# Macaron block on one core: moving a routed group ahead of four shared blocks, and one gather ahead of the last scatter

### What is the reference?

```python
x = x + 0.5 * ffn(layernorm(x))     # 8 experts, top 2, plus one shared expert, hidden 512
x = x + attention(layernorm(x))     # 16 heads, all four weights 128 x 128
x = x + 0.5 * ffn(layernorm(x))     # same weights as the first
...
def ffn(xf):
    logits = xf @ gate_w + gate_b
    top_w, top_i = top_k(logits, 2)
    gw = softmax(top_w)
    combine = (gw[:, :, None] * one_hot(top_i, 8)).sum(axis=1)
    out = 0
    for e in range(8):
        h = gelu(xf @ w1[e] + b1[e])
        out = out + combine[:, e:e+1] * (h @ w2[e] + b2[e])
    return out + gelu(xf @ ws1 + bs1) @ ws2 + bs2
```

### Which lines change?

Group 3's 20 routed blocks stand directly behind the eight shared blocks of stage 1 (they are blocks 60 to 79, and were 64 to 83), and the four shared blocks of stage 2 stand behind them (blocks 80 to 83, were 60 to 63). The first gather of stage 4 (chunk 0) is sent ahead of the last scatter (chunk 7). The last combines begin up to 11 half steps earlier, and two stores with them.

```diff
-ORDER = (("S", 0, 0, 8), ("R", 0), ("R", 1), ("R", 2), ("S", 1, 0, 8), ("S", 2, 0, 4), ("R", 3), ("R", 4),
+ORDER = (("S", 0, 0, 8), ("R", 0), ("R", 1), ("R", 2), ("S", 1, 0, 8), ("R", 3), ("S", 2, 0, 4), ("R", 4),
          ("R", 5), ("S", 2, 4, 8), ("S", 3, 0, 8))
...
-START = ((-12, -8, 0, 4), (10, 18, 26, 34), (49, 63, 75, 87), (112, 124, 136, 148), (186, 193, 201, 209), (217, 224, 231, 238))
+START = ((-12, -8, 0, 4), (10, 18, 26, 34), (49, 63, 75, 87), (112, 124, 136, 148), (175, 189, 197, 204), (212, 219, 227, 234))
...
-STORE_AT = ((196, 203, 222, 226), (230, 234, 240, 246))
...
+STORE_AT = ((181, 196, 222, 226), (230, 234, 240, 246))
...
-         ("g", 3, 2), ("f", 3, 0), ("g", 3, 3), ("f", 3, 1), ("f", 3, 2), ("f", 3, 3), ("g", 4, 0), ("g", 4, 1), ("g", 4, 2),
-         ("g", 4, 3), ("g", 5, 0), ("g", 5, 1), ("g", 5, 2), ("g", 5, 3))
...
+         ("f", 3, 1), ("f", 3, 2), ("g", 4, 0), ("f", 3, 3), ("g", 4, 1), ("g", 4, 2), ("g", 4, 3),
+         ("g", 5, 0), ("g", 5, 1), ("g", 5, 2), ("g", 5, 3))
```

More of the change, by code:

```diff
@@ L63 @@
 BIAS_AT = -10
-STORE_AT = ((196, 203, 222, 226), (230, 234, 240, 246))
-SENDS = (("f", 0, 0), ("f", 0, 1), ("f", 0, 2), ("f", 0, 3), ("f", 1, 0), ("f", 1, 1), ("f", 1, 2), ("g", 2, 0), ("f", 1, 3),
[3 rows of a table removed]
+STORE_AT = ((181, 196, 222, 226), (230, 234, 240, 246))
+SENDS = (("f", 0, 0), ("f", 0, 1), ("f", 0, 2), ("f", 0, 3), ("f", 1, 0), ("f", 1, 1), ("f", 1, 2),
[4 rows of a table added]
 def macaron_block(nc, x, wq, wk, wv, wo, gate_w, gate_b, w1, b1, w2, b2, ws1, bs1, ws2, bs2, out):
```

### What did one profiled run look like?

How to read it: one execution, slowest core, us unless ns; L and a number is a source line. 1 busy time by engine, 2 the same in 40 slices (tenths; PEclk the granted TensorE clock), 3 DMA queues, 4 the chain that set the end, 5 groups by cost and what they waited for, 6 DMA issues and landing times.

```text
span 891.2 us, 29056 instructions
## 1 busy us (share of the span) xinstructions
PE 810.8 (91%) x9578; PEld 712.5 (80%) x9578; DVE 685.4 (77%) x2142; ACT 547.6 (61%) x1256; POOL 541.2 (61%) x543
## 2 busy tenths in 40 slices
PE   2568979999999998999999999979999999999994
PEld 2346679999998898989776889868998899997774
DVE  6796887787866968787799798986876646667885
ACT  3555458776676767676545576755767666666441
POOL 3574745667774577333678755762060777777775
PEclk9988889999999999999999999998999999999998
DMA  7952545668647544525453444453445567896542
GB/s 224 270 132 74 157 110 124 146 170 178 148 138 147 129 118 104 130 69 139 107 116 112 97 106 123 119 120 75 85 140 127 142 150 153 184 186 139 144 115 86
DMA packets 232793, 118.89 MB, mean 133 GB/s; under 512 B 141583, under 2 KB 223310, under 8 KB 232654
## 3 DMA queue, kind: packets, MB, share of 16 engines
q1 hardware_dynamic: 216270, 83.44, 38.9%
q0 software_dynamic: 16384, 33.59, 15.5%
HBM read 25.99 MB, written 59.51 MB: 96 GB/s over the span
## 4 chain that ended last, share of the span: by engine, by line
PE 69%; DVE 14%; ACT 7%; issue 4%; POOL 3%; DMA 1%; ACTq 0%; POOLq 0%; SPq 0%; DVEq 0%
PE hps L665 10%; PE hps L667 9%; PE hps L666 9%; PE yps L688 9%; PE yps L689 9%; PE yps L690 9%; ACT xn L770 4%; PE c L633 3%; PE c L600 3%; DVE gl L1119 3%; POOL yg L550 3%; PE yps L680 2%; ACT g L806 2%; PE c L593 2%; DVE st L900 2%
## 5 line engine op out<-in xcount | busy, mean ns | idle before, releaser
L806 ACT ACTIVATE g<-hps,b1t 128x256 f32<-128x256 f32 (+1 forms) x832 | 351.1, 519 | 122.7 <-PE hps L667 120.9
L536 POOL DMA_INDIRECT slots_in<-xhl,idx x256 | 267.3, 1044 | 249.6 <-DVE idx L980 143.8
L1119 DVE TENSOR_TENSOR gl<-g 128x512 bf16<-128x512 f32 x480 | 314.5, 691 | 106.8 <-ACT g L806 100.6
L688 PE MATMUL yps<-w2h,g 128*128 (+1 forms) x1920 | 330.0, 220 | 2.2 <-DVE gl L1119 2.2
L689 PE MATMUL yps<-w2l,g 128*128 (+1 forms) x1920 | 329.5, 220 | 0.0
L690 PE MATMUL yps<-w2h,gl 128*128 (+1 forms) x1920 | 329.4, 220 | 0.0
L550 POOL DMA_INDIRECT yg<-slots_out,gix x256 | 265.1, 1036 | 91.3 <-issue 76.8
L665 PE MATMUL hps<-xT,w1h 128*128 128x256 bf16 (+1 forms) x832 | 246.7, 296 | 8.6 <-DMA xT<-slots_in 5.1
L666 PE MATMUL hps<-xT,w1h 128*128 128x256 bf16 (+1 forms) x832 | 246.5, 296 | 0.0
L667 PE MATMUL hps<-xT,w1l 128*128 128x256 bf16 (+1 forms) x832 | 246.4, 296 | 0.0
L688 PEld LDWEIGHTS yps<-w2h,g 128*128 128x128 bf16 x1920 | 188.5, 98 | 7.8 <-DVE gl L1119 2.8
(11 more groups left out here) (140 smaller groups left out, 664.1 us busy)
## 6 DMA issues: line engine op xcount, KB each, us to landing
slots_out<-yout SPq DMA_DIRECT2D x88, 256.0 KB
slots_in<-xhl SPq DMA_DIRECT2D x16, 512.0 KB
slots_in<-zero SPq DMA_DIRECT2D x54, 128.0 KB, 5.9
X<-in_L_attn_x_dram SPq DMA_DIRECT2D x8, 512.0 KB, 6.1
wst<-in_L_ffn_w_dram SPq DMA_DIRECT2D x16, 256.0 KB, 4.1
slots_in<-xhl,idx POOLq DMA_INDIRECT x256
yg<-slots_out,gix POOLq DMA_INDIRECT x256
out_dram<-X SPq DMA_DIRECT2D x32, 128.0 KB
```

Of the source, the lines that this page charges most:

```text
L536: pool.indirect_dma_start(xbuf[:, :], bass.IndirectOffsetOnAxis(idx[:, f % 2, a:a + 1], 0), xhl[:, f % 2, a % TILES, :], None).then_inc(sc ...
L688: pe.matmul(bank[:, t, :], gh, at_expert(w2h, e, cols), start=False, stop=False)
L806: last = act.activation(g32[:, n % 2, j, own], hps[j][:, own], ACT.Gelu, bias=b1t[:, bass.ds(e * HC + j, 1)])
L1119: dve.tensor_tensor(gl[:, g, j, :], g32[:, g, j, :], top_half(g32[:, g, j, :]), ALU.subtract).then_inc(lo_done, 1)
```

### What were the times without the change?

| | before |
|---|---|
| time, median of three runs | 896.58 us |
| the profiled execution's own time | 892.88 us |
| its span | 891.2 us |
| TensorE matmuls busy | 810.8 us (91%) |
| VectorE busy | 685.4 us (77%) |
| ScalarE busy | 547.6 us (61%) |
| GpSimd busy | 541.2 us (61%) |
| chain that ended last | PE 69%, DVE 14%, ACT 7%, issue 4%, POOL 3% |

### What was expected?

TensorE, busy 91%, was taken to bound the kernel almost everywhere, GpSimd only the last microseconds. 896.6 - 7 + 13 - 2 + 2.5 gave about 903 us, 8 in 10 between 896.5 and 909.

### Did it help?

About level: a run takes 0.43% more time than it did.

The kernel after took 896.50 us, the median of 18 runs (893.71 to 905.40), beside 893.76 us for the kernel before in 18 runs that include the first three (887.36 to 897.22). The two medians lie 2.7 us apart. The ratio is 1.0043, with a 95% interval of 1.0024 to 1.0063: slower by about 3.8 us, or 0.4%.

What follows compares the result with a forecast made beforehand.

Steps and rivals of the forecast that it cites:

- what is absorbed: Behind TensorE's wait at block 60: small TensorE waits there absorb about 2 us of it.
- the clock: After TensorE's pause at block 60: the granted clock may fall, costing 2 to 3 us, entered as 2.5.
- The main cause: Group 3's opening: block 60, now routed, starts near 491 us, and TensorE stands for about 13 us.
- Why the scatter is late: Before group 3: chunk 3's scatter can't start before 459.33 us, as chunk 4's gather ahead waits until 438.57.
- The gain at the end: Kernel's end: one gather moves ahead of chunk 7's scatter, the end hangs on the last shared add, 7 us less.
- The base: Whole kernel: the time before the change, 896.6 us, to which the forecast's terms were added.
- The rival: Between 560 and 680 us: later TensorE waits (11 us idle) mostly vanish, ending near 893 us; chance of faster 0.11.

### Why was the prediction right in its sign and its mechanism, and wrong in its size?

The kernel after is 0.4% slower (ratio 1.0024 to 1.0063), about 3.8 us; its median was 896.50 us. The prediction had 903 us, slower by 6.4 us or 0.7%, with a range whose lower edge is 896.5. The step that failed is the one on what follows behind TensorE's wait: -2 us for what is absorbed and +2.5 us for the clock, a net loss of 0.5 us. The repeated runs leave a net gain there of about 3.7 us, which is 14.6 us of wait less 7.1 us at the end less the 3.8 us measured. In the two traces the gain is 4.1 us.

- **The main cause, predicted.** Moving group 3's blocks four places forward takes away work that hid the scatter and load of its last rows. TensorE stands for 14.60 us in one piece at group 3's first block, from 482.46 to 497.06 us. With two of the four shared blocks put back in front of the group, and all else of the change kept, the kernel took 885.10 us in place of 896.50, and the wait was gone. That is the cause of the slowdown.
- **Its size.** The prediction had 13 us; its own parts add up to 12.5: 7.5 us from the time that TensorE reaches the first block to the end of the scatter, 2 us to land and 3 us to load. It was 14.60 in the kernel after, in the same parts 8.6, 1.8 and 4.3 us, and 13.50 with the new block order alone.
- **Why the scatter is late.** The prediction said that it couldn't start before chunk 4's gather ahead of it was through. That is so, but it is the smaller part. Its indices were ready only at 459.78 us, 5.3 us before it started; its own run of 26 us does most. Putting it in front of that gather could save at most 5.3 of 14.6 us. That was not tried.
- **The gain at the end, predicted.** One of the eight gathers that followed chunk 7's scatter without a break moved into a gap of GpSimd, and the end passed from the last combine (7.06 us behind the last shared add) to the last shared add. The prediction had 7 us. With the new block order alone, the gap stayed 21.03 us, the last combine ended the kernel 7.7 us behind the last shared add, and the time was 904.61 us, ratio 1.0125. Starts, stores and gather together therefore give 0.8%, about 7 us.
- **What was absorbed: 3.6 us in the traces, and not 2.** From step 56 (chunk 4's first combine) to the last shared add, before and after; the first number is the length, PE the busy time of TensorE:

```profile
sum 409.99, PE 394.26 PEld 350.21 DVE 309.54 ACT 250.03 POOL 259.00; mean PE 78.85 PEld 70.04 DVE 61.91 ACT 50.01 POOL 51.80
```

```profile
sum 420.52, PE 393.77 PEld 349.75 DVE 315.14 ACT 250.34 POOL 261.61; mean PE 78.75 PEld 69.95 DVE 63.03 ACT 50.07 POOL 52.32
```

  The stretch grows by 10.5 us (409.99 to 420.52), 4.1 less than the wait. TensorE's idle time is the length less PE: 15.73 us before and 26.75 after, of which 14.60 are the new wait. All other idle time thus fell from 15.73 to 12.15, by 3.6 us. The first part of it is this wait in the kernel before:

```profile
482.77 0.23 PE L688 MATMUL yps<-w2h,g 128*128 128x128 bf16 x1 [1.92 <-DVE gl L1119]
```

  It is gone in the kernel after, where VectorE makes this operand while TensorE stands. That is the 2 us of the prediction. The other 1.7 us are made up of small waits later on: 0.7 in the stretch shown next and 0.9 behind it.
- **The clock: a gain of 0.5 us in the traces, and not a loss of 2.5.** TensorE's busy time is 0.5 us shorter after (394.26 to 393.77). The lower clock right behind the pause did cost 1.3 us (0.50 over 2.6 us), so that by chunk 6's combine, at 570.03 us, 14.2 us of delay were there. But in one later stretch of the same work, from chunk 7's first combine to chunk 6's next scatter, the kernel after had the higher clock. The rows of this stretch before, after, and with two shared blocks in front:

```profile
603.84:645.14 41.30, 39.23 (x449) 37.09 (x448) 30.72 (x118) 25.87 (x63) 4.31 (x5) 0.91 0.39 80
```

```profile
622.15:661.33 39.18, 37.76 (x443) 35.35 (x441) 30.73 (x118) 25.71 (x63) 4.80 (x5) 0.95 0.32 84
```

```profile
605.15:642.83 37.68, 36.26 (x450) 34.49 (x448) 30.75 (x118) 25.65 (x63) 3.84 (x4) 0.99 0.34 87
```

  The second number is the length, the next TensorE's busy time, the one behind the counts the granted clock. The stretch takes 41.30 us at a clock of 0.91, 39.18 at 0.95 and 37.68 at 0.99; with the block order alone, which has the long wait too, it takes 37.64 us at 0.99, and with three shared blocks in front 39.05 at 0.95. In the trace before, the clock is at 0.50 twice in this stretch: up to about 607.5 us, behind a wait of TensorE of 5.30 us, and again from 625 to 628 us, behind one of 2.07 us. In the other four traces the second wait is 1.42 to 1.43 us and no second fall follows. Each kernel has one trace, so whether the second fall belongs to the kernel before or to this one execution is not shown. That the clock differs between executions of one kernel is: 21 runs of the kernel before had mean clocks from 0.965 to 0.981, and took 898.10 us at the first and 888.07 us at the second.
- **What stays open.** If the wait and the gain at the end are 14.6 and 7.1 us in every run, the interval of the ratio, 2.1 to 5.6 us slower, leaves a net gain behind the wait of 1.9 to 5.4 us. The traces show where 4.1 us of it were in one pair of executions. How the mean of the runs divides between vanished waits and the clock was not measured.
- **The base.** The prediction started from 896.58 us, three runs; the same kernel had 893.76 over 18. These 2.8 us are in the forecast's absolute time and not in its ratio. They push the forecast the same way as the missed gain: on 893.76 us, a loss of 6.4 us would have been 900.2 us.
- **The rival.** The way to the other side was that later TensorE waits mostly vanish behind the pause. They did not: the longest of them, a wait for the attention probabilities near 600 us, is 5.3 us in both traces, and of the 3.6 us absorbed 1.9 are the one wait directly behind the pause.

### What carries over to other kernels?

Before a group of work is moved forward, find when its last input is ready and when the engine would reach it; the blocks in between are not spare, they are the cover. Here the four shared blocks covered 30 us (from 477.88 us, where the first of them starts, to 508.33, the first routed block, in the trace before) and about 15 were needed, the wait without them. The two that were kept in the better kernel covered 16.6 us; so two could be given away and not four. Count such cover by what a step takes at that place, with its side work and its waits, and not by what the block takes where it stands alone. If a change has a gain and a loss at different places, look for a knob for each: here the gain at the end stayed with only two of the four places moved, and with only one. Whether it needs the move of the blocks at all, with the gather, starts and stores changed alone, was not run.

### What did the runs show that was not expected?

- A step with a shared block takes 5.5 us near the end of the kernel and 8.3 us in the middle, where attention work rides along and TensorE waits 1.92 us for VectorE once in two steps.
- With two shared blocks behind group 3 the kernel took 885.10 us and with one behind it 885.00; both are 0.9% faster than the kernel before (892.61 us in the same comparison). Neither has the wait of 14.6 us, and in both the last gather is in before the last shared add.
- After a pause of 14.6 us TensorE ran its first 2.6 us at the lower clock, 1.3 us lost: little beside the pause itself. A stretch of identical work about 125 us later took between 37.64 and 41.30 us in the five traces, with the clock granted in it (0.99 to 0.91). The Trainium skill's clock page, "TensorE: Matmul & The Clock Gate", Part 1, says that the number of slow matmuls at a kernel's start differs between runs of the same kernel. No run here counts them; what the runs here show is that the mean clock over a whole execution of the kernel before lay between 0.965 and 0.981 in 21 runs.
